# Two low halves of a table to GpSimd, and another split of its normalising

**Profile.** One profiled execution on the slowest core, in us unless ns is written; L12 is line 12 of the kernel. 1 busy time (PEld: TensorE's weight loads), 2 busy tenths in 40 slices (PEclk: granted clock), 3 DMA queues, 4 the chain that ended last, 5 costly groups with the idle time before them and its releaser, 6 DMA issues. The chain is left out here.

```text
span 1900.6 us, 34432 instructions
## 1 busy us (share of the span) xinstructions
PE 1559.5 (82%) x10941; PEld 1056.7 (56%) x10942; DVE 1102.7 (58%) x3885; ACT 824.3 (43%) x1557; POOL 979.2 (52%) x1085
## 2 busy tenths in 40 slices
PE   7344989878988899898588888889977998958998
PEld 7322545444545459796255555445555665536777
DVE  8673767666866676673022333333247776767775
ACT  5442433433433345573123332222138777745665
POOL 2333466656666600155566666666312455555776
PEclk9566999988989999999799999899989999978999
DMA  9153455545555530036577888788548733349993
GB/s 331 50 196 109 158 164 182 162 146 166 174 163 169 162 127 12 0 142 217 172 235 256 289 287 279 257 275 286 196 154 275 280 144 136 139 177 254 264 274 99
DMA packets 206713, 359.14 MB, mean 189 GB/s; under 512 B 30484, under 2 KB 132959, under 8 KB 206312
## 3 DMA queue, kind: packets, MB, share of 16 engines
q1 hardware_dynamic: 154072, 223.72, 35.9%
q0 software_dynamic: 44432, 126.17, 21.1%
q10 hardware_dynamic: 8064, 7.46, 1.8%
HBM read 228.46 MB, written 129.72 MB: 188 GB/s over the span
## 5 line engine op out<-in xcount | busy, mean ns | idle before, releaser
L1335 POOL DMA_INDIRECT grows<-table_dram,gsrc x663 | 642.2, 969 | 433.3 <-issue 189.9
L1267 PE MATMUL ps<-table,adj 128*128 128x512 f16 x2891 | 748.6, 398 | 41.2 <-issue 35.5
L1267 PEld LDWEIGHTS ps<-table,adj 128*128 128x128 f16 x2891 | 392.1, 145 | 254.6 <-issue 93.6
L977 DVE TENSOR_SCALAR oh_r<-iota_r,keyrem 127x128 f16<-127x128 f16 x780 | 205.2, 266 | 135.2 <-remote 85.4
L1010 ACT ACTIVATE adj<-ps 128x735 f16<-128x735 uint8 (+1 forms) x270 | 190.1, 749 | 204.6 <-PE ps L994 116.1
L978 DVE TENSOR_SCALAR oh_k<-iota_k,keyrem 127x98 f16<-127x98 f16 (+1 forms) x780 | 251.1, 324 | 0.0
L1088 DVE SCALAR_TENSOR_TENSOR tmp_d<-ps,roots,tmp_d 128x256 f32<-128x256 f32 x30 | 14.5, 483 | 297.3 <-ACT tmp_d L1294 198.7
L1216 PE MATMUL ps<-grows,oh_g 128*128 128x512 f16 x663 | 166.2, 386 | 0.9 <-DMA grows<-table_dram,gsrc 0.9
L2557 PE MATMUL ps<-wd,h_hi 128*128 x896 | 152.5, 276 | 11.0 <-DVE h_lo L2604 11.0
L994 PE MATMUL ps<-oh_k,oh_r 128*128 128x98 f16 x780 | 91.6, 203 | 83.3 <-issue 28.6
L994 PEld LDWEIGHTS ps<-oh_k,oh_r 128*128 128x128 f16 x780 | 72.1, 102 | 119.3 <-issue 66.9
(11 more groups left out here) (419 smaller groups left out, 2918.5 us busy)
## 6 DMA issues: line engine op xcount, KB each, us to landing
kept<-sorted_h SPq DMA_DIRECT2D x224, 128.0 KB
adj_dram<-adj SPq DMA_DIRECT2D x60, 367.5 KB
adj<-adj_dram SPq DMA_DIRECT2D x56, 367.5 KB
adj_dram<-adj SPq DMA_DIRECT2D x30, 551.2 KB
cv_raw<-fwd SPq DMA_DIRECT2D x64, 256.0 KB
adj<-adj_dram SPq DMA_DIRECT2D x28, 551.2 KB
table_dram<-table SPq DMA_DIRECT2D x13, 896.0 KB, 4.1
grows<-table_dram,gsrc POOLq DMA_INDIRECT x663
```

Source lines behind the costliest of these rows:

```text
L977: dve.tensor_scalar(a.oh_r[some, n % OHR, i % ROLES, :], m.iota_r[some, :], m.keyrem[some, 1, j, w:w + 1], None, ALU.is_equal)
L1267: last = pe.matmul(acc, adj[:, :, c], table[:, c, :], start=c == 0, stop=c == NT - 1)
L1335: pool.indirect_dma_start(m.grows[:, n % GR, j, :], None, m.table_dram, bass.IndirectOffsetOnAxis(ap=m.gsrc[:, g, part * BT + j:part * BT ...
```

**Timings so far.**

| | before |
|---|---|
| median of 3 runs | 1910.64 us (1910.5 to 1917.8) |
| profiled execution | 1902.75 us, span 1900.6 us |
| PE / DVE / ACT / POOL busy | 82% / 58% / 43% / 52% |
| granted TensorE clock, mean | 0.919 |
| DVE busy, 90 to 120 us | 29.77 of 30 us |
| ACT busy, 100 to 120 us | 10.54 of 20 us |
| POOL busy, 90 to 120 us | 0 us |
| PE busy, 150 to 170 us | 0 us |

**Computes.**

```python
def gcn_conv(x, W, row, col, n):            # twice, with batch norm and relu
    xl = x @ W.T
    deg = segment_sum(ones, col, n); dis = where(deg > 0, deg ** -0.5, 0)
    return segment_sum(xl[row] * (dis[row] * dis[col])[:, None], col, n)

x = x + gnn(layernorm(x), edge_index, W1, g1, b1, W2, g2, b2)
x = x + ffn(layernorm(x), fw1, fb1, fwg, fbg, fwd, fbd)  # H = gelu(x W1 + b1); the argmax expert's H Wd[e] + bd[e], times its probability
```

**Patch.** GpSimd makes the low halves of groups 3 and 5 (counted from 0), behind its three small gathers of list rows, and signals them on a semaphore of its own; VectorE skips those two. The stores and TensorE's dense product wait for the semaphore that belongs to the group. VectorE normalises 4, 4, 3, 3, 2, 2, 1 tiles of the seven groups instead of 3 of each, ScalarE the rest.

```diff
@@ -308,7 +308,7 @@
     shift, gain = take("t1_shift", [P, NT], F32), take("t1_gain", [P, NT], F32)
     assert take.next <= m.work + 8192
     S = m.short_sem
-    s_xd = S("a_xd")
+    s_xd, s_low_p = S("a_xd"), S("a_lowp")
     s_pad, s_dst, s_src, s_words, s_rows, s_kept = (S("a_" + n) for n in ("pad", "dst", "src", "words", "rows", "kept"))
     s_const, s_group, s_oh, s_hist, s_histS, s_cnt = (S("a_" + n) for n in ("const", "group", "oh", "hist", "histS", "cnt"))
     s_nodeh, s_delta, s_above, s_near, s_seen = (S("a_" + n) for n in ("nodeh", "delta", "above", "near", "seen"))
@@ -323,7 +323,9 @@
     half_words = words[:, :].bitcast(I16).rearrange("p (n k) -> p n k", k=2)
     GT = 7
     STORES = [(t, min(t + GT, NT)) for t in range(0, NT, GT)]
-    BY_DVE = 3
+    BY_DVE = (4, 4, 3, 3, 2, 2, 1)
+    POOL_LOW = (3, 5)
+    low_signal = lambda g: (s_low_p, POOL_LOW.index(g) + 1) if g in POOL_LOW else (s_lo, g + 1 - sum(k < g for k in POOL_LOW))
     NEAR = (0, 1, 2, 7)
     KPART = ((0, 8), (8, WJ))
     KBANK = (3, 4, 5, 7, 0, 1)
@@ -365,7 +367,7 @@
             for to, par in ((m.bn_g1, a.g1), (m.bn_b1, a.b1), (m.bn_g2, a.g2), (m.bn_b2, a.b2)):
                 sp.dma_start(to[:, :], par.rearrange("(f p) -> p f", p=P)).then_inc(s_par, 16)
         for t0, t1 in STORES:
-            sp.wait_ge(s_lo, t1 // GT)
+            sp.wait_ge(*low_signal(t0 // GT))
             store_table(sp, m, m.table1, t0, t1, s_out)
         sp.wait_ge(s_par, 64)
         sp.wait_ge(s_kept, 32)
@@ -386,7 +388,7 @@
 
         def normalise(g):
             t0, t1 = STORES[g]
-            for i in range(t0 + BY_DVE, t1):
+            for i in range(t0 + BY_DVE[g], t1):
                 last = act.activation(m.x[:, i, :], m.x[:, i, :], ACT.Identity, bias=shift[:, i:i + 1], scale=gain[:, i:i + 1])
             last.then_inc(s_xn, 1)
         act.wait_ge(s_shift, 1)
@@ -469,6 +471,10 @@
         for c in range(NR):
             pool.indirect_dma_start(lrow[:, c, :], None, m.edge_rows,
                                     bass.IndirectOffsetOnAxis(ap=lidx[:, c:c + 1], axis=0)).then_inc(s_lrow, 16)
+        for g in POOL_LOW:
+            t0, t1 = STORES[g]
+            pool.wait_ge(s_hi, g + 1)
+            pool.tensor_tensor(m.table1[:, t0:t1, C:], m.x[:, t0:t1, :], m.table1[:, t0:t1, :C], ALU.subtract).then_inc(s_low_p, 1)
         pool.wait_ge(s_gsrc, 1)
         pool.wait_ge(s_out, 16 * len(STORES))
 
@@ -687,7 +693,7 @@
 
         for i in range(len(STORES) + 1):
             if i < len(STORES):
-                for t in range(STORES[i][0], STORES[i][0] + BY_DVE):
+                for t in range(STORES[i][0], STORES[i][0] + BY_DVE[i]):
                     last = dve.tensor_scalar(m.x[:, t, :], m.x[:, t, :], gain[:, t:t + 1], shift[:, t:t + 1], ALU.mult, ALU.add)
                 last.then_inc(s_xd, 1)
             if i == KEYS_AT:
@@ -720,7 +726,7 @@
                 scales[5](dve)
                 scales[3](dve)
                 dve.sem_inc(scales[4], 1)
-            if i > 0:
+            if i > 0 and i - 1 not in POOL_LOW:
                 low(i - 1)
         for piece in range(NPIECE):
             self_loops(dve, m, 0, piece)
@@ -728,7 +734,7 @@
 
     lead = Names()
     lead.sync, lead.scalar, lead.gpsimd, lead.tensor, lead.vector = sync, scalar, gpsimd, tensor, vector
-    lead.s_lo, lead.tiles = s_lo, GT
+    lead.low_signal, lead.tiles = low_signal, GT
     return lead
 
 
@@ -1262,7 +1268,7 @@
                 if c in (6, 22, 38) and (6, 22, 38).index(c) < len(mine):
                     gather_batch(pe, mine[(6, 22, 38).index(c)])
                 if i == 0 and lead:
-                    pe.wait_ge(lead.s_lo, c // lead.tiles + 1)
+                    pe.wait_ge(*lead.low_signal(c // lead.tiles))
                 if i < nd:
                     last = pe.matmul(acc, adj[:, :, c], table[:, c, :], start=c == 0, stop=c == NT - 1)
                     if second and c in QUARTERS:
```

**Outcome.** About level: a run takes 0.41% more time than it did.

The changed kernel is slower: 1918.49 us, the median of 42 runs (1909.37 to 1933.92), against 1911.14 us for the kernel before, also of 42 runs (1901.44 to 1923.78). The ratio is 1.0041, with a 95% interval of 1.0027 to 1.0054, so 7.8 us slower (5.2 to 10.3). The profiled execution took 1914.31 us, its span is 1911.4 us.

What follows compares the result with a forecast made beforehand. VectorE was taken as the busiest engine before the first aggregation; its last low half, waiting for ScalarE's last high half, would end 3.3 us sooner and gathering would follow: 1910.6 - 3.3 gives 1907 us, range 1898 to 1914.

Steps and rivals of the forecast that it cites:

- The step that failed: Table preparation: two low halves, 4.04 us, come off VectorE; GpSimd, idle there, makes them in about 5.2 us each.
- the strongest way to the other side: GpSimd's two operations slow VectorE's beside them and TensorE's 26.33 us stall grows 10.5 us: about 1921 us; slower 0.07.
- a later wait of TensorE: TensorE's 26.33 us stall up to 171.19 us, during the first gathers, should move with them; adverse case: grows 10.5 us.
- The rest of the sum: Before the first aggregation: last low half ends near 114.0 us instead of 117.25, 3.3 us gained.
- ScalarE's last high half: End of table preparation: it ends near 111.9 us instead of 114.6, and VectorE waits for it before its last low half.
- The other split of the normalising: Table preparation: two of VectorE's 21 normalised tiles, 0.35 us each, come off it.
- A store misplaced: Table stores: group 3's starts some 3 us later, group 5's near 108.5 us, still ahead of the last; neither delays it.
- A term too large: GpSimd's low halves: 0.737 us for 128x256 f32, so about 5.2 us for 1,792 columns.

Runs made afterwards that it cites:

- both parts undone: Changed source with three tiles of each group and all seven low halves on VectorE again, against the kernel before: ratio 0.9982 (0.9962 to 1.0003), -3.4 us.

**Why the prediction was wrong.**

The forecast was 1907 us, 3.3 us under the kernel before, in a range of 1898 to 1914, with 0.78 on a change within 0.5%. Measured was 1918.5 us, 0.41% slower: inside that class, but on the other side and outside the range.

**The main cause.** GpSimd's subtraction stops the VectorE instruction beside it for its whole length. The two took 3.58 and 3.71 us, and beside them a VectorE one-hot took 3.61 us instead of 0.25 and three list instructions 4.06 instead of 0.67: 6.75 us lost, to save two low halves of 2.02 us each. Shown by adding the same two subtractions to the kernel before, with a result that nothing uses: the preparation of the table, from t_shift, the last scale made for it, to the end of its last low half, grew from 44.5 to 51.3 us, and the kernel by 8.7 us (4.5 to 12.8). Shown again by leaving them out of the changed kernel (ScalarE wrote zeros in their place): 41.9 us instead of 48.0.

**The step that failed: the work moved to an idle engine was taken to be free.** The sum gave GpSimd's operation a length and asked only whether the stores would come late. It named the slowing of VectorE as the strongest way to the other side, but put no price on it except through a later wait of TensorE that would grow by 10.5 us. That wait did not grow: from the first gather to the matmul that ends it, 49.1 us before and after. The price lay in the VectorE instructions beside the two subtractions, 6.75 us in all, more than the 4.04 us that were moved.

**The rest of the sum held, as far as the preparation goes.** It had the last low half 3.3 us sooner; without GpSimd's subtractions it came 2.6 us sooner, with ScalarE writing zeros instead. That is extra work, and it held up the last high half by about 0.65 us: the copies of blocks ahead of it began 2.51 us after TensorE's first transpose instead of 1.87 in the kernel before. In that kernel's time the gain did not show: it measured 1.3 us slower than before (3.2 faster to 5.7 slower). Put the stops in, and -3.3 + 6.75 gives +3.45 us, where the changed kernel's trace shows +3.5. The forecast that VectorE would then wait for ScalarE's last high half was right: 1.26 us of idle time before the last low half. The other split of the normalising is worth what it was counted at, 0.7 us of the preparation (43.8 instead of 44.5 with it alone), too little to see in the time (ratio 1.0006, 0.9977 to 1.0034).

**A store misplaced, without effect.** The prediction had group 3's store start some 3 us later than before and group 5's near 108.5 us, 35.8 us after the start of t_shift. Group 3's low half ended 26.2 us after that start in the changed kernel and 29.6 us before, so sooner and not later; group 5's ended after 40.4 us, later than forecast. Both were done well ahead of the last one, at 48.0 us.

**A term too large, without effect.** GpSimd's subtraction was put at 5.2 us, by scaling a 256-column one of 0.737 us; it took 3.58. That a fixed part of the short instruction was scaled with it is the likely reason; no run tests it.

**The sign was in the profile before.** The row that priced GpSimd gave 727, 737 and 1732 ns as least, median and greatest length of one and the same 128x256 instruction. The greatest was read past. It is a single instruction of the 56, and it started while VectorE was in an instruction with two inputs, which ended at 1888.63 us; GpSimd's ended 0.57 us behind it:

```profile
1887.02 1.61 DVE L2604 TENSOR_TENSOR h_lo<-back,h_hi 128x1024 f16<-128x1024 f32 x1 [0.57 <-ACT h_hi L2573]
...
1887.47 1.73 POOL L2534 TENSOR_TENSOR out_rows<-part_rows,x_rows 128x256 f32<-128x256 f32 x1
```

The timelines show more of it, ahead of the change. In the kernel before, GpSimd's cast of the edges began after a VectorE instruction with two inputs had ended (60.80 + 2.29 = 63.09 us) and took 1.56 us:

```profile
60.80 2.29 DVE L1888 SCALAR_TENSOR_TENSOR w1f_abs<-w1f_abs 128x2048 f32<-128x2048 f32 x1
63.01 2.38 DVE L604 BATCH_NORM_STATS2 ln_st<-x_sb 128x6 f32<-128x256 f32 x7
63.12 1.56 POOL L466 CAST chunkf<-edges 60x1664 f32<-60x1664 uint8 x1 [1.62 <-DMA edges<-edge_rows,win_row]
```

In the changed kernel's trace it began inside it (63.48 to 65.77 us) and took 2.99:

```profile
63.48 2.29 DVE L1894 SCALAR_TENSOR_TENSOR w1f_abs<-w1f_abs 128x2048 f32<-128x2048 f32 x1
65.68 2.38 DVE L610 BATCH_NORM_STATS2 ln_st<-x_sb 128x6 f32<-128x256 f32 x7
```

```profile
64.20 2.99 POOL L468 CAST chunkf<-edges 60x1664 f32<-60x1664 uint8 x1 [1.51 <-DMA edges<-edge_rows,win_row]
```

Not every instruction takes part: the seven of batch norm's statistics, which then ran beside the cast, took 2.38 us, as they did in the kernel before. The Trainium skill, "SBUF — State Buffer", section "Who interferes with whom", has a rule of this shape: GpSimd shares a pair of ports with VectorE, held by one of them for a whole instruction while the other "fully blocks"; on VectorE's side it concerns instructions with two inputs in SBUF, and copies, casts and `tensor_scalar` in the modes that use both ports. The traces agree as far as they go: the VectorE instructions stretched beside the subtractions were tensor_scalar ones, those that held GpSimd up had two inputs, and where the starts lie clearly apart the first one won (2.99 us for a GpSimd cast of 1.56; 4.23 for a GpSimd subtraction of 3.58). The port itself, and the mode that an instruction ran in, no trace shows.

**What stays open.** The trace accounts for 3.5 of the 7.8 us (5.2 to 10.3). The changed kernel gave the same ratio, 1.0041, when it was timed again in a series in which the kernel before took 1889.3 us, so the rest of about 4 us is unlikely to be chance alone, though with 12 runs the second interval (3.2 to 12.3 us) holds 3.5. The kernels with GpSimd's subtractions measured 1.6 to 4.3 us more than their preparation explains, and of the three without them two did so by 1.8 us (the new split alone) and 3.9 us (ScalarE's zeros) and the third, with both parts undone, came out 3.4 us faster at an unchanged preparation. A small part may lie between the first gather and the matmul that ends TensorE's long wait: this took 48.0 to 48.1 us in the three traces of the experiments without GpSimd's subtractions and 48.7 to 48.9 in the three with them, 0.7 us more, but 49.1 us in both traces of the first pair. Behind that the single traces scatter by more than the rest that is sought. Where it arises was not found.

**What to carry to other kernels.**

Work moved from a busy VectorE to an idle GpSimd is not moved off it if VectorE's instructions beside it stop meanwhile: price it as GpSimd's length against VectorE's. Here 3.6 us of standstill bought 2.0 us, so, as far as these runs go, an offload pays only where VectorE would wait anyway, or runs instructions that are not held. Before such a move, look at how far the greatest length of one shape lies above its median on both engines, and at what the other engine ran at that moment.

**What the runs showed of the hardware.**

- A VectorE instruction that is held up counts as busy, not as idle: VectorE was busy for 1105.3 us (58%) in the changed kernel against 1102.7 (58%) before, though it had 4.7 us less work, and among what VectorE waited for from 95 to 125 us GpSimd does not appear. The length of single instructions shows it.
- The hold went both ways and lasted to the end of the other engine's instruction: VectorE's tensor_scalar ones took 3.61, 3.65, 4.06 (three) and 4.31 us (three) beside GpSimd's 3.57 to 4.23, and GpSimd's cast 2.99 instead of 1.56 us beside a two-input VectorE one. A VectorE copy of a 128x49 tile took 0.89 to 1.09 us in the six traces in which it ran into one of GpSimd's casts, and 0.19 in the two in which the casts were over. VectorE's statistics were not held, nor ScalarE.
- GpSimd's gathers did not hold VectorE that way: in the first 200 us of the eight traces the longest single one-hot beside them took 0.57 us.
- GpSimd subtracts 128x1792 f32 in 3.58 us and VectorE in 2.02: 1.8 times as long.
